# A conditioned attention block with a modulated layer: its opening rewritten around host-made layouts

### Which function is being tuned?

```python
q_word, k_word, v_word = split(x @ c_attn_w + c_attn_b, 3)          # x: (128, 128, 512)
k_img = cond @ uk_w.T + uk_b;  v_img = cond @ uv_w.T + uv_b          # cond: (128, 512)
k = concat([k_img, k_word]);   v = concat([v_img, v_word])
scores = q @ k.T / sqrt(32);   scores = where(causal, scores, -10000.0) + mask
x = x + (softmax(scores) @ v) @ c_proj_w + c_proj_b
w = weight * cond[:, None, :] / sqrt(512)                            # weight: (512, 512)
w = w * rsqrt(sum(w * w, axis=2) + 1e-8)
x = x + einsum('boi,bil->bol', w, x.reshape(b, in_f, img_size))
```

### Which lines change?

The host now hands over the condition, both image weights and the layer's weight already transposed, and the four per-feature biases as one array. TensorE's transposes and ScalarE's moves out of PSUM are gone. Three bias rows that go to all partitions are loaded near the end of the loads. The weights of Q, K and V are staged as three blocks of columns, K's first, each loaded and split in two halves. The high and low parts of the projection weight are made between those of K and Q, and those of the layer's weight inside step 0. GpSimd squares the layer's weight before its step 0, and does the last four operations of the inverse root in step 1. The image part of V and the `vrow` rows are made by TensorE inside step 0, after its scores. VectorE has an order of its own for step 0, with both block transposes ahead of the K and Q parts of pair 1, and the reciprocal of the root behind them. Steps after step 1 have the same work in the same order.

The diff, cut to its core:

```diff
-            sp.dma_start(cond_nat, cond).then_inc(cond_loaded, 16)
+
+            def load_w(m):
+                for half in range(2):
+                    n = slice(2 * half, 2 * half + 2)
+                    sp.dma_start(w_stage[m][:, n, :], w_v[:, n, w_columns[m]]).then_inc(w_loaded[2 * m + half], 16)
+
+            sp.dma_start(condT, condT_in).then_inc(cond_loaded, 16)
+            sp.dma_start(ukT, ukT_in).then_inc(uk_loaded, 16)
...
-            sp.dma_start(uk_nat, uk_w.rearrange("(o p) i -> p o i", p=P)).then_inc(uk_loaded, 16)
-            for c in range(NC):
-                sp.dma_start(w_stage[c], w_v[:, c, :]).then_inc(w_loaded[c], 16)
-                if c == 0:
...
-            for o in range(NC):
-                sp.dma_start(uv_nat[o], uv_w[P * o:P * o + P, :]).then_inc(uv_loaded, 16)
-            sp.wait_ge(w_hi_done, 2)
-            sp.wait_ge(w_lo_done, 2)
-            l_v = l1w[0, :, :, 0].rearrange("(s d) i -> d s i", d=NC)
-            for d in range(NC):
-                sp.dma_start(l_nat[d], l_v[d]).then_inc(l_loaded, 16)
...
-            sp.dma_start(rows_of(wp_stage), wproj.rearrange("(c p) n -> p c n", p=P)).then_inc(wp_loaded, 16)
+            load_w(0)
+            sp.dma_start(biases[:].rearrange("p n c -> p (n c)"), biases_in).then_inc(bias_loaded, 16)
+            load_w(1)
+            load_w(2)
+            sp.dma_start(wp_stage, wproj.rearrange("(c p) n -> p c n", p=P)).then_inc(wp_loaded, 16)
+            sp.wait_ge(xlo_done, 1)
+            load_xt(Pair(1))
+            sp.dma_start(l_stage, l1T_in).then_inc(l_loaded, 16)
+            sp.dma_start(ysc[:], ysc_in).then_inc(ysc_loaded, 16)
             sp.wait_ge(mask_zero, 1)
             load_mask(Pair(0))
-
+            sp.dma_start(uvT, uvT_in).then_inc(uv_loaded, 16)
+            for dst, src in ((pbias[:], bproj), (vb_bc, bqkv[2 * E:3 * E]), (uvb_bc, uv_b)):
+                sp.dma_start(dst, src.partition_broadcast(P)).then_inc(rows_loaded, 16)
+            load_x(Pair(0))
...
-            load_x(Pair(0))
-            sp.wait_ge(xlo_done, 1)
-            load_xt(Pair(1))
             sp.wait_ge(vrow_stored, 16)
             load_vrow(Pair(0))
...
             def take_p(p, b):
 
                 sp.wait_ge(p_sent[b], p.count(64, 64))
+                if p.k == 0:
+                    sp.wait_ge(unit_done, DN + 1)
                 sp.dma_start(pT[b][:].rearrange("p i h q -> p i (h q)"),
                              pblocks[b].rearrange("j a i f -> (j a) i f")).then_inc(p_placed[b], 16)
...
+            def square_weights():
+                pool.wait_ge(ysc_loaded, 16)
+                y_chunks = ysc[:].rearrange("p b c -> p c b")
+                nc.gpsimd.tensor_tensor(ysq, y_chunks, y_chunks, ALU.mult).then_inc(wsq_done, 1)
+                pool.wait_ge(l_loaded, 16)
+                pool.wait_ge(unit_done, KIMG + 1)
+                for c in range(NC):
+                    nc.gpsimd.tensor_tensor(w_sq[:, c], l_stage[:, c], l_stage[:, c], ALU.mult).then_inc(wsq_done, 1)
...
+            def refine_demod_root():
+
+                pool.wait_ge(dn_step, 2)
+                nc.gpsimd.tensor_tensor(dn_r, dn_t, dn_t, ALU.mult).then_inc(dn_newton, 1)
+                pool.wait_ge(dn_newton, 1)
+                nc.gpsimd.tensor_tensor(dn_r, dn_r, dn_u, ALU.mult).then_inc(dn_newton, 1)
+                pool.wait_ge(dn_newton, 2)
+                nc.gpsimd.tensor_scalar(dn_r, dn_r, -0.5 * WSCALE, 1.5 * WSCALE, ALU.mult, ALU.add)\
+                    .then_inc(dn_newton, 1)
+                pool.wait_ge(dn_newton, 3)
+                nc.gpsimd.tensor_tensor(dnorm[:].rearrange("p b d -> p d b"), dn_t, dn_r,
+                                        ALU.mult).then_inc(dn_newton, 1)
+
+            square_weights()
...
                             .then_inc(sel_done, 1)
+                if p.k == 1:
+                    refine_demod_root()
                 normalize(p, 0, range(NC))
...
             keep_xT_hi(Pair(0))
-            for n in range(NC):
-                keep_unit(UK + n, uT[n], bank(UK + n)).then_inc(unit_kept, 1)
             keep_w_hi(0)
+            act.wait_ge(bias_loaded, 16)
+            keep_image(KIMG, kimgT, ukbias)
             keep_w_hi(1)
-            act.wait_ge(bias_loaded, 16 * 7)
-            keep_image(KIMG, kimgT, ukbias)
             keep_w_hi(2)
-            keep_w_hi(3)
-            act.wait_ge(unit_kept, KIMG + 1)
+            act.wait_ge(unit_kept, 1)
             keep_k_hi(Pair(0))
-            for n in range(NC):
-                keep_unit(UV + n, uT[n], bank(UV + n)).then_inc(unit_kept, 1)
-            keep_q_hi(Pair(0))
-            keep_image(VIMG, vimgT, uvbias)
-            act.wait_ge(w_lo_done, NC)
-            for c in range(NC):
-                keep_unit(L1 + c, l_hi[:, c].rearrange("p d s -> p (d s)"), bank(L1 + c))
-                nc.scalar.activation(w_sq[:, c].rearrange("p d s -> p (d s)"), bank(L1 + c),
-                                     ACT.Square).then_inc(unit_kept, 1)
-            act.wait_ge(wp_loaded, 16)
-            nc.scalar.activation(wp_hi[:].rearrange("p c n -> p (c n)"), wp_stage, ACT.Copy).then_inc(w_hi_done, 1)
+            keep_wp_hi(0)
+            keep_q_hi(Pair(0), 0)
+            keep_wp_hi(1)
+            keep_q_hi(Pair(0), 1)
...
+                    if not back and n < 2:
+                        keep_l_hi(n)
...
+                if not back:
+                    keep_image(VIMG, vimgT, uvbias)
                 exps(p, 1, range(H))
-                if back:
...
                 if not back:
                     act.wait_ge(dn_step, 1)
                     nc.scalar.activation(dn_r, dn_u, ACT.Sqrt).then_inc(dn_root, 1)
...
+                if back:
+                    keep_yx_hi(p.at(-1), 0)
+                if ahead:
+                    keep_k_hi(p.at(1))
+                if back:
+                    keep_yx_hi(p.at(-1), 1)
+                if ahead:
+                    keep_q_hi(p.at(1), 0)
+                    keep_q_hi(p.at(1), 1)
...
+            def keep_wp_lo(half):
+                n = slice(2 * half, 2 * half + 2)
+                dve.wait_ge(wp_hi_done, half + 1)
+                splits_low(wp_lo[:, n, :], wp_stage[:, n, :], wp_hi[:, n, :]).then_inc(wp_lo_done, 1)
+
+            def keep_l_lo(half):
+                n = slice(2 * half, 2 * half + 2)
+                dve.wait_ge(l_hi_done, half + 1)
+                splits_low(l_lo[:, n], l_stage[:, n], l_hi[:, n]).then_inc(l_lo_done, 1)
+
+            def make_vrow():
+                dve.wait_ge(unit_done, VROW + 1)
+                dve.wait_ge(vrow_ready, 1)
+                nc.vector.tensor_tensor(vrow_st, vb_bc, BANKS[VROW], ALU.subtract).then_inc(vrow_ready, 1)
+
             keep_xT_lo(Pair(0))
-            for c in range(NC):
-                dve.wait_ge(w_hi_done, c + 1)
-                splits_low(w_lo[:, c, :], w_stage[c], w_hi[:, c, :]).then_inc(w_lo_done, 1)
-            dve.wait_ge(bias_loaded, 16 * 7)
+            keep_w_lo(0)
+            keep_w_lo(1)
+            keep_w_lo(2)
+            keep_k_lo(Pair(0))
+            keep_wp_lo(0)
+            keep_q_lo(Pair(0), 0)
+            keep_wp_lo(1)
+            keep_q_lo(Pair(0), 1)
+            dve.wait_ge(rows_loaded, 16 * 3)
             nc.vector.tensor_tensor(vb_bc, vb_bc, uvb_bc, ALU.subtract).then_inc(vrow_ready, 1)
...
-            dve.wait_ge(unit_done, VROW + 1)
-            dve.wait_ge(vrow_ready, 1)
-            nc.vector.tensor_tensor(vrow_st, vb_bc, bank(VROW), ALU.subtract).then_inc(vrow_ready, 1)
-            for c in range(NC):
-                dve.wait_ge(unit_kept, L1 + c)
-                splits_low(l_lo[:, c].rearrange("p d s -> p (d s)"), bank(L1 + c),
-                           l_hi[:, c].rearrange("p d s -> p (d s)")).then_inc(l_lo_done, 1)
...
             def take_demod_sum():
...
+            def first_step(p):
+                keep_xT_lo(p.at(1))
+                row_max(p, 0, 0)
+                row_max(p, 0, 1)
+                row_max(p, 1, 0)
+                make_vrow()
+                row_max(p, 1, 1)
+                keep_l_lo(0)
+                keep_l_lo(1)
+                invert_sum(p, 0)
+                keep_v(p, 0)
+                keep_v(p, 1)
+                dve.wait_ge(wsq_done, 1 + NC)
+                transpose_blocks(p, 0)
+                take_demod_sum()
+                invert_sum(p, 1)
+                transpose_blocks(p, 1)
+                keep_k_lo(p.at(1))
+                keep_q_lo(p.at(1), 0)
+                keep_q_lo(p.at(1), 1)
+                invert_demod_root()
 
             def step(p, back, ahead):
+                if not back:
+                    return first_step(p)
...
                     keep_k_lo(p.at(1))
                 if back:
                     keep_yx_lo(p.at(-1), 1)
-                if not back:
-                    invert_demod_root()
                 if ahead:
                     keep_q_lo(p.at(1), 0)
                 if back:
```

(159 more changed lines are left out.)

75 lines of the change are left out of this document (17 added, 58 removed).

### Where does the old version spend its time?

The page is one execution under the profiler, slowest core; times in us unless marked ns, Lnnn a source line. Parts: engine busy times, 40 slices in busy tenths (PEclk is TensorE's granted clock), DMA queues, the critical chain, the costliest instruction groups (busy, mean ns, idle before and its releaser), DMA issues.

```text
span 2298.0 us, 60978 instructions
## 1 busy us (share of the span) xinstructions
PE 2243.3 (98%) x22688; PEld 1997.6 (87%) x22688; DVE 1840.2 (80%) x6545; ACT 1545.5 (67%) x5668; POOL 1152.6 (50%) x969
## 2 busy tenths in 40 slices
PE   7799999999999999999999999999999999999995
PEld 6689889889889889889889889889889889889885
DVE  3788888888888888888888888888888888887883
ACT  4667667667667767767767767767767767767762
POOL 0455455455455455455455455455455455455452
PEclk9899999999999999999999999999999999999997
DMA  5375676675676676675675676675676675676663
GB/s 193 104 213 172 181 204 181 182 211 173 181 209 177 179 206 179 181 205 177 180 208 171 185 212 175 179 213 174 180 209 176 180 212 174 182 202 180 181 194 96
DMA packets 168730, 423.67 MB, mean 184 GB/s; under 512 B 17776, under 2 KB 34160, under 8 KB 152048
## 3 DMA queue, kind: packets, MB, share of 16 engines
q1 hardware_dynamic: 168432, 419.76, 62.4%
HBM read 251.67 MB, written 168.03 MB: 183 GB/s over the span
## 4 chain that ended last, share of the span: by engine, by line
PE 91%; DMA 3%; ACT 2%; DVE 2%; POOL 1%; SPq 1%; issue 1%; POOLq 0%; DVEq 0%
PE B L729 17%; PE A L691 11%; PE A L692 10%; PE A L693 10%; PE B L691 10%; PE B L692 10%; PE B L693 10%; PE att L759 9%; PE att L770 5%; DMA pT<-p_blocks 1%; ACT S L398 1%; DMA p_blocks<-pB 1%; POOL S L330 1%; POOL yx L319 0%; DVE pB L555 0%
## 5 line engine op out<-in xcount | busy, mean ns | idle before, releaser
L330 POOL TENSOR_TENSOR S<-S,rz 128x512 f32<-128x512 f32 x512 | 554.5, 1108 | 534.7 <-DVE rz L548 534.7
L398 ACT ACTIVATE S<-S,nmax 128x129 f32<-128x129 f32 x2048 | 794.7, 406 | 2.2 <-DVE nmax L544 2.1
L537 DVE CUSTOM_DVE_ANT_0 S<-S,maskb 128x129 f32<-128x129 f32 x2048 | 619.5, 370 | 73.8 <-POOL S L350 73.3
L460 ACT ACTIVATE S<-att 128x1032 f32<-128x1032 f32 x256 | 266.1, 1039 | 568.7 <-PE att L759 568.7
L350 POOL TENSOR_SCALAR_AFFINE_SELECT S<-S 128x1024 f32<-128x1024 f32 x256 | 291.9, 1141 | 552.5 <-ACT S L460 552.5
L398 ACT ACTIVATION_READ_ACCUMULATOR S<-S,nmax 128x1 f32 x2048 | 418.6, 204 | 0.0
L555 DVE STREAM_TRANSPOSE pB<-S 128x2048 f32<-128x2048 f32 x128 | 295.3, 2307 | 78.0 <-POOL S L330 78.0
L691 PE MATMUL A<-xT_hi,w_hi 128*128 128x256 f32 x1024 | 295.9, 289 | 7.8 <-DVE w_lo L499 7.8
L691 PE MATMUL A<-yx_hi,l_hi 128*128 128x256 f32 x1024 | 290.2, 283 | 8.9 <-DVE yx_lo L499 8.9
L692 PE MATMUL A<-yx_lo,l_hi 128*128 128x256 f32 x1024 | 290.2, 283 | 0.0
L693 PE MATMUL A<-yx_hi,l_lo 128*128 128x256 f32 x1024 | 289.8, 283 | 0.0
(11 more groups left out here) (95 smaller groups left out, 5440.3 us busy)
## 6 DMA issues: line engine op xcount, KB each, us to landing
p_blocks<-pB SPq DMA_DIRECT2D x512, 256.0 KB, 4.1
pT<-p_blocks SPq DMA_DIRECT2D x128, 1024.0 KB, 5.7
xT<-in_xt SPq DMA_DIRECT2D x64, 512.0 KB, 4.8
xin<-in_x SPq DMA_DIRECT2D x64, 512.0 KB, 5.5
vrow<-v_rows SPq DMA_DIRECT2D x64, 512.0 KB, 3.9
out<-xb SPq DMA_DIRECT2D x64, 512.0 KB, 8.5
maskb<-in_mask_Bx1x1xS_ff SPq DMA_DIRECT2D x64, 128.0 KB, 8.4
S<-in_L_cond_c_attn_w SPq DMA_DIRECT2D x2, 768.0 KB, 8.4
```

Source lines behind the costliest of these rows:

```text
L330: nc.gpsimd.tensor_tensor(s, s, rz[:, b, heads].unsqueeze(2).to_broadcast([P, HC, P]), ALU.mult).then_inc(norm_done, 1)
L398: last = nc.scalar.activation(S[b][:, h, :], S[b][:, h, :], ACT.Exp, bias=nmax[:, b, h:h + 1], accum_out=zsum[:, b, h:h + 1])
L460: nc.scalar.activation(S[n // 2][:, heads, :].rearrange("p (c j) k -> p j c k", c=2), scores[:, :, :, 0:KEYS], ACT.Copy, scale=QSCALE).the ...
L537: last = nc.vector.tensor_tensor_reduce(out=S[b][:, h, :], in0=S[b][:, h, :], in1=maskb[:, p.slot, b, :], scale=1.0, scalar=LOWEST, op0=AL ...
```

### How fast was the old version?

| quantity | value |
|---|---|
| median of 3 executions | 2299.49 us (2299.44 to 2302.14) |
| the profiled execution's own time | 2299.74 us |
| its span | 2298.0 us |
| TensorE matmul busy | 2243.3 us, 98% of the span |
| VectorE busy | 1840.2 us, 80% |
| ScalarE busy | 1545.5 us, 67% |
| GpSimd busy | 1152.6 us, 50% |
| granted TensorE clock, mean | 0.99 |
| HBM read and written | 251.67 and 168.03 MB |

### What happened to the run time?

The kernel now needs 1.3% less time.

| | before | after |
|---|---|---|
| median | 2299.47 us (4 executions, 2299.39 to 2302.14) | 2269.23 us (4 executions, 2268.99 to 2270.28) |
| ratio to before, 95% interval | 1 | 0.9867, 0.9849 to 0.9884 |
| span of the profiled execution | 2298.0 us | 2268.5 us |
| TensorE matmul busy | 2243.3 us | 2228.2 us |

The account below looks back on a forecast made before the run. TensorE, busy for 98% of the span, was taken as the bound, so only its steady start could move: 17 us sooner, less 0 to 5 us, net about 14.5 us. Forecast 2285 us, 8 in 10 between 2278 and 2292.5.

Parts of the forecast that it names:

- Where the change acts: Whole span: TensorE is busy for 98%, so only the start of steady work moves, showing whole in the end time.
- The loads: Opening, down to the three bias rows: about 9.8 MB at 244 GB/s, about 40 us.
- The first row maximum behind the loads: Step 0 on VectorE: row maxima wait for the loads and begin at about 43 us, some 17 us earlier.
- The second stretch: First row maximum to the Q parts of pair 1, 30.6 us before: expected 0 to 5 us longer.
- Repeats the same work in every later step: Steps after the opening: TensorE's work there is the same, so no gain or loss was counted for them.
- The other side: Opening: broadcast rows land near 57 us, holding VectorE and V; about 2302 us; chance of slower 0.03.
- the first stretch: Opening up to step 0's first row maximum, at 60.24 us before: expected to end some 17 us earlier.

### Why was the prediction wrong?

The main cause of the gain is the order of the opening, not the missing transposes. With the host's layouts kept and the old order put back, the kernel took 2288.4 us, against 2269.2 us with both and 2299.5 us with neither: 19.2 of the 30.2 us go with the order, each of these ratios being known to about 4 us. The step of the prediction that failed is its price for the stretch up to the first row maximum of step 0: it took that stretch to be as long as the loads, and the loads for slower than they were. Step by step:

- **Where the change acts: right.** The prediction said that only the moment at which the steady work starts can move, and that an earlier start shows whole at the end. GpSimd's bias addition of step 1 starts 26.9 us earlier, and the span is 29.5 us shorter.
- **The loads: wrong, and this is the largest term.** The prediction took 9.8 MB at 244 GB/s, so 40 us, for the loads up to the three bias rows that go to all partitions, put the first row maximum behind them, and so expected it 17 us earlier. The last rows were in use at 29.2 us and the maximum came 27.6 us earlier. 244 GB/s was a mean over 10 us of the kernel before that held a hole: 131 GB/s in its first half and 356 in its second; after the change the same 10 us move 400 GB/s. Scattered loads can make such a hole: with the four small biases loaded in pieces of 4 bytes again, SyncE issues them for 4.57 us, the next 5 us move 277 GB/s instead of 390, and the rows are used 2.2 us later.
- **The first row maximum behind the loads: wrong as the path.** With those scattered loads back, the maximum starts 1.8 us later, but Q's low part of pair 1, which releases step 1's scores, ends only 0.2 us later. With the old order put back the rows were in use at 21.7 us, and the maximum still came at 51.6 us. In the changed kernel the chain goes from K's weight block, landed at 10.3 us, through TensorE's products, and does not pass the rows' landing. What moved the start was the order of the work ahead of the scores: K's weight block first (with K's last the time is 2276.2 us, 7.0 us more) and the token block of pair 1 loaded early (late, with V's image made first, 2276.8 us, where V's image first alone gives 2271.7 us).
- **The second stretch, from the first row maximum to Q's low part: right.** It was expected 0 to 5 us longer, and measured 31.6 against 30.6 us. The inverse root off the chain was counted as 6 us; put back, it makes the time 6.8 us longer. V's image inside step 0 was counted as a cost there; made before the scores again, it changes the median by 2.4 us, less than is resolved, so that term is not shown either way.
- **"Repeats the same work in every later step": right of the work, wrong of its time.** The median step went from 34.39 to 34.32 us, about 4 us from step 1 to step 63. With one unused tile of 64 bytes put behind the bias array, the steps took 34.39 us again and the kernel 2273.2 us, 3.9 us more. So where the tiles behind the biases start sets this, and the sum had no term for it.
- **The other side did not come.** It would have needed bias rows that land near 57 us; they were in use at 29.2 us.

So of the 15.7 us that the forecast of 14.5 us lacked, about 10.6 us are the first stretch (17 us counted, 27.6 us measured), 1.5 us the second (2.5 us longer in the middle of its range, 1.0 us measured), and 4 us a steady step that the prediction took for fixed. The remaining 8.4 us of the opening, between the old order on new layouts and the kernel before, were not split: transposes, moves out of PSUM, bias loads and row lengths stay together there, and their cause is open. The new order with the transposes kept was not run either, so how much it would give by itself is not shown.

### What carries over to other kernels?

When a stretch of loads is to be costed, read the rate in slices short enough to show holes, and take the full slices as the bound for a queue that is kept fed. Then ask whether the first results wait for these loads at all. In an opening, follow what the first scores wait for and load that first; here a weight block, a token block and an inverse root that stood in the way cost 5 to 7 us of the median each. When a small tile is added, dropped or merged, look at where all tiles behind it now start: 64 bytes moved a matmul-bound loop by 0.2%.

### What was not expected of the hardware?

- Matmuls of one kind took 282 ns on average with 64 unused bytes behind the bias array, as in the kernel before, and 279 ns without them; a step of 34.32 us became one of 34.39 us. A shift of about 1 KB changed nothing (34.31 us). Counted from the tiles' sizes, the slower place is at multiples of 128 bytes and the faster one 64 bytes beside them. Which of the moved tiles does it was not tried.
- The loads ran at 400 GB/s over 10 us. The Trainium skill, page "DMA: Bandwidth & Descriptors", section "Specifications", gives about 358 GB/s as one core's share of HBM, half of what two cores get together, and 435 GB/s as the ceiling of the ports. With one core running, this trace lies above the first and below the second, and the measurement decides.
- The granted clock of the opening differs between executions. In the profiled execution with the 64 bytes, TensorE had 0.50 (1.2 GHz) from 30 to 35 us and 0.61 from 35 to 40 us, and 0.62, 0.50 and 0.85 from 65 to 80 us; in that of the kernel after 0.57 and 1.00, and 0.66, 1.00 and 1.00. Its Q's low part ended 2.1 us later and its step 1 came 4.7 us later than in the kernel after, and it took 2278.4 us where its kernel's median is 2273.2 us. So a single profile of an opening is read with its clock beside it.
- The first products ran slowly where the profile prints a clock of 1.00. The 32 products of K's image took 5.74 us from 6.42 us into the kernel after, the 32 of V's image 3.73 us from 42.17 us. The trace's first record of the clock begins at 10.45 us, and a stretch without a record is printed as 1.00. Up to 10.4 us the products of K's image start 213 ns apart, and from 10.5 us on 112 ns, as those of V's image do. With V's image first the record begins at 11.41 us, with the old order back at 12.79 us, and the spacing changes there too. By their spacing these first products ran at the lower of the two levels (1.2 GHz), and a printed 1.00 ahead of the first record says nothing.
